# A decoder layer whose queries and keys are projected already transposed, with a new order of the attention steps and of the shared expert's steps

## The chip, the core and the metric

The kernel runs on one core of a Trainium2 chip. Its time is the time on the device in microseconds (us), the median of the runs; lower is better. The profile is one execution of the same program.

## What is computed

A layer of a decoder for 4 sequences of 1024 tokens, 256 numbers each. Three blocks follow each other, and each result is added to its input and normalised.

```
x = layernorm(x + self_attention(x))     # 16 heads of 64, segments of 128 tokens, 16 memory keys per head
x = layernorm(x + cross_attention(x))    # 16 heads of 16, 77 context rows
x = layernorm(x + experts(x))            # 8 experts, 2 per token, and a shared one; hidden size 352

# self_attention, for each segment of 128 tokens:
xn = x * rsqrt(mean(x * x)) * g
q, k, v = split(xn @ w_qkv.T)            # 3 * 16 heads * 64
q, k = rope(q), rope(k)                  # pairs (even, odd) of a head turned by an angle of the token
k, v = concat(memory_k, k), concat(memory_v, v)          # 144 keys per segment
p = softmax(q @ k.T / 8, causal within the segment)
out = (p @ v) @ w_out.T
```

## The kernel before, in words

All engines walk the same list of steps, ATTENTION, and each executes what it owns of a step. The list is written out by hand (BEFORE, and ORDER for each segment, lines 60 and following) and turned into steps by segment_steps. There are 32 segments of 128 tokens and 8 tiles of 4 segments. From the second tile on, the cross-attention and router of the tile before (LAYER) are mixed between the segment's steps by mixed(). The last tile's cross-attention is mixed with the shared expert, and behind it come the routed experts, two groups of 39 tiles of 128 pairs, and then the shared expert for tiles 4 to 7 with the weighted sums and final norms (shared_steps, combine_steps, expert_steps).

Letters of the steps, for segment n: x transposes one half of x (TensorE), and ACT and DVE write it as two f16 parts, high and low. p0 to p3 project 512 columns of queries or keys, tokens on the partitions, 6 matmuls each (high*high, high*low, low*high for two halves); p4 and p5 do the same for values. DVE multiplies p0 to p3 by cosine and sine from PSUM (L1230 to L1233; the angles are already multiplied by the reciprocal root of the token in step g, L1199), POOL adds the two parts (roped, L1044), r0 to r3 transpose the result by heads (L1116, 4 transposes each), and ACT copies it to q_transposed or k_transposed (L1349, L1353). s0 to s3 compute scores of four heads each in two banks of PSUM: two matmuls write the causal mask (L1128), then four heads are added, of 64 rows each (L1132). DVE takes the minimum (L1238), ACT the exponentials with their sums (L1361). n0 to n3 are the reciprocal (DVE) and the product with it (POOL, L1053 and L1055), t0 to t3 transpose the probabilities (L1139), and ACT copies them (L1371). m0 and m1 transpose those of the memory keys (L1143), a0 is the weighted sum of values (L1153 and L1162, two banks), and y0 and y1 are the halves of the output projection (L1171), which DVE adds to x. Capital letters in ORDER belong to the segment before.

Every step that writes PSUM takes the next of eight banks in a ring, in the order of the list (USE). TensorE waits before a step until the bank's use eight uses earlier is drained. The engines other than TensorE work through their own shares strictly in the order of the list.

An f32 matmul is two instructions of its kind in the trace (the 512 score matmuls are 1024), a transpose one.

In the last part, up is the gate and up projection of a third of the hidden size for a tile of 512 tokens (L1573), hi is its splitting into two f16 parts (L1745 ACT, L1660 DVE), down projects back for two blocks of 128 tokens (L1583), add adds the gathered values of the routed experts (DVE L1701; POOL gathers them, L1542), and fs, fr, fn are the statistics, root and scaling of the final norm (DVE, POOL, ACT L354).

At the start SP loads the gain, the identity and x; ACT's queue loads w_qkv in six chunks. When the last chunk has landed, SP loads eight small things (the masks, the memory values and keys), then w_out and the cross-attention's weights.

Of the kernel before, what the change touches and what calls it, by code (L numbers as in the profile page):

```python
# [7 lines left out]
F16 = mybir.dt.float16  # L8
# [39 lines left out]
RMS_SCALE = QKV_X * QKV_W  # L48
# [7 lines left out]
BEFORE = "w0 x0 x1 g w1 p0 w2 p1 w3 p2 r0 w4 p3 r1 w5 p4 r2 p5 r3 wo x0 x1".split()  # L56
ORDER = "g0 T2 s0 p0 n0 p1 T3 M1 s1 p2 r0 n1 A0 s2 t0 r1 p3 Y0 n2 t1 m0 s3 r2 p4 Y1 x0 n3 p5 x1 r3".split()


def segment_steps(s):  # L60


    if s < 0:
        first = True
        for step in BEFORE:
            kind, k = step[0], step[1:]
            if kind == "w":
                yield ("w", len(CHUNKS) if k == "o" else int(k))
            elif kind == "g":
                yield ("gain", 0)  # L70
            elif kind == "x":
                yield ("x", 0 if first else 1, int(k))
                first = first and k == "0"
            else:
                yield (kind, 0, int(k))
        return
    for step in ORDER:
        kind, k = step[0], int(step[1:])
        n = {"x": s + 2, "p": s + 1, "r": s + 1, "g": s + 1}.get(kind, s - 1 if kind.isupper() else s)
        if 0 <= n < SEGS:  # L80
            yield ("gain", n) if kind == "g" else (kind.lower(), n, k)
# [49 lines left out]
def attention_steps():  # L131

    work = [("load", 0), ("ss", 0, 0), ("ss", 0, 1), ("ss", 0, 2), ("ss", 0, 3)]
    for step in segment_steps(-1):
        work += [("sr", 0), step] if step[0] == "gain" else [step]
# [65 lines left out]
def expert_steps():  # L201
# [35 lines left out]
    while shared or ready:  # L237
# [13 lines left out]
AHEAD = 18  # L251
GATHERS = 4
USES = {kind: 1 for kind in "x p r t m y ck cv cb tx cq cs ca cw to co t2 cr kp".split()}
USES["a"] = USES["cs"] = USES["s"] = 2
# [628 lines left out]
def self_attention(nc, c):  # L883
# [6 lines left out]
    with ExitStack() as ctx:  # L890
# [24 lines left out]
        rope = sb("rope_tile", [P, 2, NB, 3, ROPE_HALF])  # L915
        rope_r = sb("rope_scaled", [P, 2, 3, ROPE_HALF])
        xT = sb("x_transposed_split", [P, 2, 2, KD, SEG], F16)
        rot_a = sb("rot_cos", [P, 2, 512])
        rot_b = sb("rot_sin", [P, 2, 512])
        roped = sb("roped", [P, 4, 8, DH])  # L920
        qT = sb("q_transposed", [P, 2, H // 2, SEG])
        kt = sb("k_transposed", [P, 2, H // 2, NK])
# [6 lines left out]
        pmT = sb("mem_probs_transposed", [P, 2, SEG])  # L929
        sums = sb("probs_sum", [P, H])  # L930
# [6 lines left out]
        rope_in = [sem("rope_in0"), sem("rope_in1")]  # L937
# [14 lines left out]
        s_rope = sem("rope_scaled_ready")  # L952
# [12 lines left out]
        SMALL = 16 * 8  # L965
# [4 lines left out]
        def _(sp):  # L970

            rw.credit(sp)
            sp.sem_inc(s_roped, 1)

            def load(T):

                if T >= 3:
                    sp.wait_ge(c.s_x2, NB * (T - 2))
                if T >= 2:
                    sp.wait_ge(s_rope, NB * (T - 1))  # L980
                    sp.sem_inc(c.s_wait, 1)
                sp.dma_start(c.xy[:, T % 3, :, :], x_d[rows(T), :].rearrange("(t p) d -> p t d", p=P)).then_inc(x_in[T % 3], 16)
                sp.dma_start(rope[:, T % 2, :, :, :], dram["rope"][rows(T), :, :].rearrange("(t p) c j -> p t c j", p=P)
                             ).then_inc(rope_in[T % 2], 16)
# [3 lines left out]
            load(0)  # L988
# [864 lines left out]
```

## Time and profile before

| | us |
|---|---|
| median of 3 runs | 1522.08 |
| lowest, highest | 1519.71, 1523.2 |
| the profiled execution's own time | 1529.66 |
| its span, first to last instruction | 1527.6 |
| TensorE busy (matmuls) | 1393.8 |
| ScalarE (ACT), VectorE (DVE), GpSimd (POOL) busy | 830.9, 827.7, 667.5 |

The busy time is the time in which at least one instruction of the engine is under way; for matmuls it contains the time in which a result runs through the array while the next one is fed, so a stretch in which TensorE is 97% busy may still have short gaps. "Granted clock" is the share of TensorE's full clock of 2.4 GHz; its lower level is 0.5. Times in the trace count from the start of the span.

### The profile page before, as it was taken

Reading aid. Unit: us, or ns where it says so; the run is one execution under the profiler, and the core shown is the slowest. Engines: PE = TensorE matmul, PEld = TensorE weight load, DVE = VectorE, ACT = ScalarE, POOL = GpSimd, SP = SyncE. Lnnn points to the kernel's source line nnn. Section 1 sums busy time; section 2 is a strip of 40 time slices with the busy share of each in tenths; the row PEclk is TensorE's granted clock in tenths of the full one; section 3 lists DMA queues with packets and bytes.
Section 4 is the critical chain, followed back from the end, with each engine's and each line's share of the span. In section 5 each row is a group of like instructions: output and inputs, shape, how many; then the busy total and the mean of one; then the engine's idle time right before and its main releaser. Section 6 shows DMA issues by size and latency. Waiting matters only on the chain. (4 is left out here: it accounts for less than half of the span.)

```text
span 1527.6 us, 30199 instructions
## 1 busy us (share of the span) xinstructions
PE 1393.8 (91%) x10360; PEld 992.4 (65%) x10360; DVE 827.7 (54%) x2103; ACT 830.9 (54%) x2365; POOL 667.5 (44%) x744
## 2 busy tenths in 40 slices
PE   3899999999999999989989999998988899999965
PEld 1566677677767667755766776685566677776633
DVE  4555564665655566475635657543543544555354
ACT  4566665765566666645646656654534344445422
POOL 2455564554464455445435545432641350431172
PEclk9999999999999999979998999999999999999987
DMA  7081101101300210110011002004752452453241
GB/s 209 1 274 46 42 22 54 35 22 42 101 21 21 69 42 22 54 37 22 21 54 35 21 32 74 12 1 135 247 173 67 151 182 83 138 159 111 90 128 55
DMA packets 100639, 118.59 MB, mean 78 GB/s; under 512 B 17942, under 2 KB 88899, under 8 KB 100496
## 3 DMA queue, kind: packets, MB, share of 16 engines
q1 hardware_dynamic: 80480, 75.80, 15.7%
q10 hardware_dynamic: 13872, 24.09, 4.8%
q0 software_dynamic: 6144, 16.79, 3.5%
q8 instruction: 91, 1.49, 0.4%
q14 instruction: 52, 0.43, 0.1%
HBM read 64.61 MB, written 52.04 MB: 76 GB/s over the span
## 5 line engine op out<-in xcount | busy, mean ns | idle before, releaser
L1110 PE MATMUL ps_work<-w_qkv_split,x_transposed_split 128*128 128x512 f16 x1152 | 287.7, 391 | 14.9 <-DVE x_transposed_split L1218 8.9
L1361 ACT ACTIVATE probs<-ps_work,score_bias 128x144 f32<-128x144 f32 x512 | 187.8, 380 | 148.9 <-DVE score_bias L1238 148.9
L1044 POOL TENSOR_TENSOR roped<-rot_cos,rot_sin 128x512 f32<-128x512 f32 x128 | 165.7, 1295 | 143.5 <-DVE rot_sin L1233 143.4
L1053 POOL TENSOR_TENSOR probs<-probs,sum_reciprocal 128x512 f32<-128x512 f32 x128 | 137.7, 1076 | 139.0 <-DVE sum_reciprocal L1246 138.9
L1110 PEld LDWEIGHTS ps_work<-w_qkv_split,x_transposed_split 128*128 128x128 f16 x1152 | 110.3, 100 | 134.8 <-issue 34.9
L1230 DVE TENSOR_TENSOR rot_cos<-ps_work,rope_scaled 128x512 f32<-128x512 f32 x128 | 87.7, 685 | 84.9 <-PE ps_work L1110 72.0
L1238 DVE TENSOR_REDUCE score_bias<-ps_work 128x2 f32<-128x288 f32 x256 | 104.4, 449 | 52.9 <-PE ps_work L1132 52.1
L1542 POOL DMA_INDIRECT x_scores<-values_by_expert,pair_place x64 | 63.7, 996 | 144.9 <-DMA values_by_expert<-pairs_out 98.1
L1646 DVE SCALAR_TENSOR_TENSOR silu_gate<-ps_m,silu_gate 128x352 f32<-128x352 f32 (+2 forms) x102 | 57.3, 562 | 117.2 <-PE ps_m L1610 71.7
L541 POOL TENSOR_TENSOR x_scores<-x_scores,x_max 128x1232 f32<-128x1232 f32 x32 | 72.0, 2249 | 99.5 <-DVE x_max L726 99.4
L1361 ACT ACTIVATION_READ_ACCUMULATOR probs<-ps_work,score_bias 128x1 f32 x512 | 104.7, 204 | 0.0
L1371 ACT COPY probs_transposed<-ps_work 128x512 f32<-128x512 f32 x128 | 76.1, 595 | 45.0 <-PE ps_work L1139 42.3
L1629 PE MATMUL ps_m<-w_down_split,x_then_y 128*128 (+1 forms) x702 | 90.5, 274 | 9.8 <-DVE pairs_transposed_split L1679 9.1
L1132 PE MATMUL ps_work<-k_transposed,q_transposed 64*128 64x144 f32 x1024 | 98.8, 312 | 0.0
L1171 PE MATMUL ps_work<-w_out_split,ads_out_transposed_split 128*128 128x256 f16 x768 | 97.3, 278 | 0.0
L1171 PEld LDWEIGHTS ps_work<-w_out_split,ads_out_transposed_split 128*128 128x128 f16 x768 | 76.5, 100 | 24.6 <-issue 4.5
L1610 PE MATMUL ps_m<-w_gate_split,pairs_transposed_split 128*128 x468 | 85.6, 320 | 6.5 <-ACT pairs_out L1771 5.9
L1732 ACT ACTIVATE silu_gate<-ps_m 128x352 f32<-128x352 f32 (+2 forms) x102 | 50.3, 494 | 75.6 <-PE ps_m L1610 39.9
L1132 PEld LDWEIGHTS ps_work<-k_transposed,q_transposed 64*128 64x128 f32 x1024 | 71.0, 188 | 31.0 <-issue 31.0
L1529 POOL DMA_INDIRECT tokens_by_expert<-x_to_scatter,pair_place x64 | 63.5, 992 | 57.9 <-DVE tile_expert L822 31.1
L1067 POOL TENSOR_TENSOR expert_weights_split<-expert_weights,expert_weights_split 128x768 f16<-128x768 f32 x27 | 44.4, 1644 | 99.8 <-ACT expert_weights L1335 99.8
L1610 PE MATMUL ps_m<-w_up_split,pairs_transposed_split 128*128 x468 | 85.0, 319 | 1.4 <-DVE x_then_y L1688 1.4
(224 smaller groups left out, 2989.9 us busy)
## 6 DMA issues: line engine op xcount, KB each, us to landing
expert_split<-expert_weights_split ACTq DMA_DIRECT2D x27, 384.0 KB, 2.6
tokens_by_expert<-zero_rows SPq DMA_DIRECT2D x2, 4992.0 KB, 26.0
x_then_y<-tokens_by_expert SPq DMA_DIRECT2D x78, 128.0 KB
values_by_expert<-pairs_out SPq DMA_DIRECT2D x78, 128.0 KB
x_then_y<-in_x SPq DMA_DIRECT2D x8, 512.0 KB, 4.0
x_rows<-x_heads_then_x SPq DMA_DIRECT2D x8, 512.0 KB, 4.9
x_split_rows<-x_transposed_split SPq DMA_DIRECT2D x8, 512.0 KB, 2.8
acc<-x_rows SPq DMA_DIRECT2D x8, 512.0 KB, 5.3
```

The source lines that it names most:

```text
L541: pool.tensor_tensor(x, x, bcast(c.mx[:, t % 2, :].rearrange("p (g h) -> p g h", g=KD), 3, NCTX), ALU.subtract).then_inc(c.s_sub, 1)
L1044: pool.tensor_tensor(roped[:, k, :, :].rearrange("p h (s j) -> p s h j", s=2), rot_a[:, k % 2, :].rearrange("p (s h j) -> p s h j", s=2, h=8),
L1053: pool.tensor_tensor(prob[:, heads, 0:SEG], prob[:, heads, 0:SEG], bcast(rc[:, heads], 2, SEG), ALU.mult).then_inc(s_norm, 1)
L1110: ins = pe.matmul(at, xT[:, s % 2, zx, h, :], wqkv[:, zw, h, ch * 512:(ch + 1) * 512], start=(h == 0 and z == 0), stop=(h == KD - 1 and z ...
L1132: ins = pe.matmul(out[z][:, p * NK:(p + 1) * NK], qT[half, cur, 2 * k + p, :], kt[half, cur, 2 * k + p, :], start=False, stop=(p == 1))
L1171: ins = pe.matmul(at[:, 0:D], oT[:, zo, 4 * k + j, :], wo[:, zw, 4 * (j // 2) + 2 * k + j % 2, :], start=(j == 0 and z == 0), stop=(j == 3 ...
L1230: dve.tensor_tensor(rot_a[:, k % 2, :].rearrange("p (q j) -> p q j", q=16), at.rearrange("p (q j) -> p q j", q=16), bcast(cos, 1, 16), ALU ...
L1238: dve.tensor_reduce(nm[:, 4 * k:4 * k + 4].rearrange("p (h z) -> p z h", z=2)[:, z, :], c.slot(use + z)[:, 0:2 * NK].rearrange("p (h k) -> ...
L1361: ins = act.activation(prob[:, head, :], c.slot(use + z)[:, p * NK:(p + 1) * NK], ACT.Exp, bias=nm[:, head:head + 1], scale=-1.0, accum_ou ...
L1371: act.copy(pT[:, 4 * k:4 * k + 4, :], at.rearrange("p (h t) -> p h t", h=4)).then_inc(drained, 1)
L1610: ins = pe.matmul(ps_m[:, u % 4, 0:I], xq[:, q % 2, zx, k, :], w_e, start=(k == 0 and p == 0), stop=(k == KD - 1 and p == 2))
L1629: ins = pe.matmul(at[:, 0:D], hQ[0:m, q % 2, zh, n * P:(n + 1) * P], w_t, start=(n == 0 and p == 0), stop=(n == len(IT) - 1 and p == 2))
```

## The change

Queries and keys are projected transposed: the weights are the stationary operand and 256 tokens (two segments, a pair) are the moving one. A step q0 to q7 gives, for one pair, 128 dimensions (32 for each of four heads) of the even and of the odd members in the two halves of a bank, in 12 matmuls of 256 columns. The angles are therefore transposed too: rope is loaded once at the start for one sequence, four times side by side, transposed in four steps c0 to c3, and kept. x is multiplied by its reciprocal root ahead of the transposition (step u, ACT) instead of the angles and the values. POOL's addition writes straight into q_rotated and k_rotated, so r0 to r3 and their copies are gone, as is step g. A score matmul now has 32 rows instead of 64 and a head needs two of them; four heads lie at the four places of 32 rows. A score step is two instead of four per segment, each takes four banks, and its second half on DVE and ACT is a step of its own, e.

In the list, EVEN and ODD segments differ: four q steps lie behind the first score step of each segment (q4 to q7 of the current pair in an even one, q0 to q3 of the next pair in an odd one), and a0 and y0 of the segment before lie in front of the second. In the last part two up steps run ahead of down, a down step waits for each third of the hidden size separately, and fn comes four pieces later. The excerpts follow in this order: the lists, SP's loads, POOL's and TensorE's share of q, the scores, DVE's share of q, ACT's u, and the last part.

```
-ORDER = "g0 T2 s0 p0 n0 p1 T3 M1 s1 p2 r0 n1 A0 s2 t0 r1 p3 Y0 n2 t1 m0 s3 r2 p4 Y1 x0 n3 p5 x1 r3".split()
+BEFORE = "c0 c1 c2 c3 u0 u1 w0 x0 x1 x2 x3 w1 q0 q1 w2 q2 w3 q3 w4 v0 w5 v1 wo".split()
+EVEN = "s0 q4 e0 q5 T2 M1 q6 T3 n0 q7 A0 n1 v0 Y0 s1 Y1 e1 t0 u0 v1 u1 t1 n2 m0 x0 x1 n3 x2 x3".split()
+ODD = "s0 q0 e0 q1 T2 M1 q2 T3 n0 q3 A0 n1 v0 Y0 s1 Y1 e1 t0 v1 t1 n2 m0 n3".split()
...
+            for u in range(2):
+                for r in range(4):
+                    sp.dma_start(rope[:, :, u, r, :], dram["rope"][0:TB * TT, u, :].rearrange("(n p) j -> p n j", p=P)).then_inc(s_angles, 16)
...
+                     *((kt[32 * e:32 * e + 32, r, u, :, SEG:NK],
+                        dram["mem_k"][DH * (e % 2) + 32 * u:DH * (e % 2) + 32 * u + 32, e // 2:H // 2:2, e % 2, :])
+                       for r in range(2) for u in range(2) for e in range(4))]
...
+                if kind == "q":
+                    pool.wait_ge(*rw.done(USE[step]))
+                    if r > 0:
+                        for e in range(4):
+                            pool.wait_ge(*rw.full(USE["s", 2 * r - 1, k // 4] + e))
+                    dst = (qT, kt)[k % 2][:, :, :, k // 2, 0:SEG]
...
+                if kind == "q":
+                    for u in range(2):
+                        cols = slice(first + u * 256, first + u * 256 + P)
                         for h in range(KD):
+                            for z, (zw, zx) in enumerate(PASSES):
+                                ins = pe.matmul(at[:, u * 256:(u + 1) * 256], wqkv[:, zw, h, cols], xT[:, r % 2, zx, h, :],
+                                                start=(u == 0 and h == 0 and z == 0), stop=(u == 1 and h == KD - 1 and z == 2))
...
+                    pe.wait_ge(s_roped, s // 2 * 8 + 4 * k + 4)
+                    out = [c.slot(use + e) for e in range(4)]
+                    for e in range(4):
+                        pe.matmul(out[e][:, 0:2 * NK], identb[:, :], cmask[:, :, :], start=True, stop=False)
+                    for j in range(2):
+                        for u in range(2):
+                            for e in range(4):
+                                own = slice(32 * e, 32 * e + 32)
+                                ins = pe.matmul(out[e][:, j * NK:(j + 1) * NK], qT[own, cur, u, 2 * k + j, :],
+                                                kt[own, cur, u, 2 * k + j, :], start=False, stop=(j == 1 and u == 1))
...
+                    dve.scalar_tensor_tensor(out=a, in0=t, scalar=scale, in1=bcast(cos, 1, 2), op0=ALU.mult, op1=ALU.mult)
+                    dve.scalar_tensor_tensor(out=b[:, 0], in0=t[:, 1], scalar=-scale, in1=sin, op0=ALU.mult, op1=ALU.mult)
+                    dve.scalar_tensor_tensor(out=b[:, 1], in0=t[:, 0], scalar=scale, in1=sin, op0=ALU.mult, op1=ALU.mult
...
+                if kind == "u":
+                    act.activation(xs[:, n % 2, :], c.xy[:, T % 3, b, :], ACT.Copy, scale=rstd[:, n:n + 1]).then_inc(s_xs, 1)
...
-    pieces = [[("up", tiles[0], 0)]]
+    pieces = [[("up", tiles[0], 0)], [("up", tiles[0], 1)]]
     for j in tiles:
-        pieces += [[("up", j, 1), ("hi", j, 0)], [("up", j, 2), ("hi", j, 1)],
-                   [("hi", j, 2)] + ([("split_rows", j + 2)] if j + 2 in tiles and j > 0 else [])]
-        pieces += ([[("up", j + 1, 0)]] if j != tiles[-1] else []) + [[("down", j, 0)], [("down", j, 1)]]
+        pieces += [[("up", j, 2), ("hi", j, 0)],
+                   [("hi", j, 1), ("hi", j, 2)] + ([("split_rows", j + 2)] if j + 2 in tiles and j > 0 else [])]
+        pieces += ([[("up", j + 1, 0)], [("up", j + 1, 1)]] if j != tiles[-1] else []) + [[("down", j, 0)], [("down", j, 1)]]
...
-            ready, norms = ready + norms[0:3], norms[3:]
+            ready, norms = ready + norms[0:2] + [[]] * LATE + norms[2:3], norms[3:]
...
                 if kind == "down":
-                    pe.wait_ge(s_hlo, LO["hi", j, len(IT) - 1] + 1)
-                    for t in (2 * u, 2 * u + 1):
-                        for n, (m0, m) in enumerate(IT):
+                    for n, (m0, m) in enumerate(IT):
+                        pe.wait_ge(s_hlo, LO["hi", j, n] + 1)
+                        for t in (2 * u, 2 * u + 1):
```

## Rows read from the trace of the kernel before

**Rows 1.** Stretches; busy us and (instructions) of each engine, granted clock, DMA.
```profile
50.00:1054.00 1004.00, 959.30 (x7443) 686.48 (x7441) 570.50 (x1512) 613.10 (x1888) 495.58 (x547) 0.97 0.14 46
1443.00:1528.00 85.00, 55.89 (x293) 32.69 (x290) 42.89 (x104) 22.23 (x41) 41.54 (x48) 0.84 0.29 90
```
**Rows 2.** TensorE in order of time, one segment without cross-attention; start, duration, instructions.
```profile
105.94 0.41 PE L1128 MATMUL ps_work<-causal_mask,identity_bf 128*128 128x288 bf16 x2 [0.53 <-ACT k_transposed L1349]
106.28 0.76 PE L1132 MATMUL ps_work<-k_transposed,q_transposed 64*128 64x144 f32 x8
106.97 2.76 PE L1110 MATMUL ps_work<-w_qkv_split,x_transposed_split 128*128 128x512 f16 x12
...
117.51 0.60 PE L1116 MATMUL ps_work<-identity,roped 128*128 128x128 f32 x4
117.95 1.46 PE L1110 MATMUL ps_work<-w_qkv_split,x_transposed_split 128*128 128x512 f16 x6
119.24 1.47 PE L1171 MATMUL ps_work<-w_out_split,ads_out_transposed_split 128*128 128x256 f16 x12
120.55 0.60 PE L1139 MATMUL ps_work<-identity,probs 128*128 128x128 f32 x4
...
128.30 0.41 PE L1128 MATMUL ps_work<-causal_mask,identity_bf 128*128 128x288 bf16 x2 [0.53 <-ACT k_transposed L1349]
```
**Rows 3.** Waits of TensorE from 50 to 1054 us; total, times, longest.
```profile
PE ps_work L1128 <- ACT k_transposed L1349: 9.6, 14, 1.8
```
**Rows 4.** Groups by line and shape; busy us, mean ns of one, idle before.
```profile
L1116 PE MATMUL ps_work<-identity,roped 128*128 128x128 f32 x512 | 80.1, 280 | 0.0
L629 PE MATMUL ps_work<-ctx_v_blocks,x_probs_transposed 128*128 128x136 f32 x560 | 70.5, 281 | 2.6 <-ACT x_probs_transposed L864 2.6
L1361 ACT ACTIVATE probs<-ps_work,score_bias 128x144 f32<-128x144 f32 x512 | 187.8, 380 | 148.9 <-DVE score_bias L1238 148.9
L1349 ACT COPY k_transposed<-ps_work 128x512 f32<-128x512 f32 x64 | 38.6, 602 | 6.5 <-PE ps_work L1116 6.5
L1230 DVE TENSOR_TENSOR rot_cos<-ps_work,rope_scaled 128x512 f32<-128x512 f32 x128 | 87.7, 685 | 84.9 <-PE ps_work L1110 72.0 <-issue 12.8
L1251 DVE SCALAR_TENSOR_TENSOR ads_out_transposed_split<-ps_work,ads_out_transposed_split 128x512 f16<-128x512 f32 x64 | 43.6, 691 | 64.1 <-ACT ads_out_transposed_split L1376 63.9
L1044 POOL TENSOR_TENSOR roped<-rot_cos,rot_sin 128x512 f32<-128x512 f32 x128 | 165.7, 1295 | 143.5 <-DVE rot_sin L1233 143.4
L1053 POOL TENSOR_TENSOR probs<-probs,sum_reciprocal 128x512 f32<-128x512 f32 x128 | 137.7, 1076 | 139.0 <-DVE sum_reciprocal L1246 138.9
```
**Rows 5.** The start in order of time, SP's queue, ACT and TensorE.
```profile
17.44 1.36 SPq L996 DMA_DIRECT2D mem_v_blocks<-in_mem_v  x2
...
37.01 1.92 ACT L1315 ACTIVATE w_out_split<-x_scores 128x2048 f16<-128x2048 f32 x1
...
41.71 0.64 PE L1128 MATMUL ps_work<-causal_mask,identity_bf 128*128 128x288 bf16 x2 [5.13 <-issue]
```
**Rows 6.** TensorE in order of time in the last part.
```profile
1457.50 5.63 PE L1583 MATMUL ps_m<-shared_down_split,hidden_shared 128*128 128x256 f16 x36 [3.67 <-DVE hidden_shared L1660]
...
1474.44 5.68 PE L1583 MATMUL ps_m<-shared_down_split,hidden_shared 128*128 128x256 f16 x36 [3.54 <-DVE hidden_shared L1660]
1485.28 2.74 PE L1573 MATMUL ps_m<-x_split_loaded,shared_gate_split 128*128 128x512 f16 x6 [5.15 <-ACT silu_gate L1732]
...
1496.96 5.78 PE L1583 MATMUL ps_m<-shared_down_split,hidden_shared 128*128 128x256 f16 x36 [2.44 <-DVE hidden_shared L1660]
...
1510.57 5.78 PE L1583 MATMUL ps_m<-shared_down_split,hidden_shared 128*128 128x256 f16 x36 [2.66 <-DVE hidden_shared L1660]
```
**Rows 7.** ACT and POOL in order of time in the last part.
```profile
1482.67 2.07 ACT L354 ACTIVATE out_tile<-acc,ln_final_shift,ln_final_rstd 128x256 f32<-128x256 f32 x4 [9.75 <-POOL ln_final_shift L347]
...
1449.08 0.95 POOL L1542 DMA_INDIRECT x_scores<-values_by_expert,pair_place  x1 [0.30 <-issue]
1450.33 0.95 POOL L1542 DMA_INDIRECT x_scores<-values_by_expert,pair_place  x1 [0.30 <-issue]
```

More of the change, by code:

```diff
@@ L133, in attention_steps @@
     work = [("load", 0), ("ss", 0, 0), ("ss", 0, 1), ("ss", 0, 2), ("ss", 0, 3)]
-    for step in segment_steps(-1):
-        work += [("sr", 0), step] if step[0] == "gain" else [step]
+    work += [("sr", 0)] + list(segment_steps(-1))
     own = []
@@ L1061, in _ @@
                     pool.wait_ge(s_sq, (T + 1) * NB)
-                    pool.tensor_scalar(rstd[:, own], ms[:, own], RMS_EPS * RMS_SCALE ** 2, None, ALU.add).then_inc(s_rms, 1)
+                    pool.tensor_scalar(rstd[:, own], ms[:, own], RMS_EPS, None, ALU.add).then_inc(s_rms, 1)
                     pool.wait_ge(s_rms, 2 * T + 1)
@@ L1232, in _ @@
[L1232 to L1239 removed]
+                    if i < 2:
+                        dve.wait_ge(*rw.done(USE["c", 0, TB * NB // 2 - 1]))
+                    else:
+                        dve.wait_ge(s_roped, i - 1)
@@ new lines, in _ @@
+                    dve.scalar_tensor_tensor(out=b[:, 1], in0=t[:, 0], scalar=scale, in1=sin, op0=ALU.mult, op1=ALU.mult
+                                             ).then_inc(drained, 1)
+                if kind in "se":
+                    s, k = step[1:]
+                    use = USE["s", s, k]
+                    for e in (0, 1) if kind == "s" else (2, 3):
+                        own = slice(8 * k + 4 * (e // 2), 8 * k + 4 * (e // 2) + 4)
+                        dve.wait_ge(*rw.full(use + e))
+                        dve.tensor_reduce(nm[:, own].rearrange("p (j q) -> p q j", j=2)[:, e % 2, :],
+                                          c.slot(use + e)[:, 0:2 * NK].rearrange("p (h k) -> p h k", h=2),
@@ L1338, in _ @@
                     act.wait_ge(*rw.full(use))
-                    act.activation(xT[:, n % 2, 0, k, :], at[:, 0:P], ACT.Copy, scale=QKV_X).then_inc(s_xhi, 1)
-                if kind == "p" and step[2] >= 4:
+                    act.activation(xT[:, n // 2 % 2, 0, k, n % 2 * SEG:n % 2 * SEG + SEG], at[:, 0:P], ACT.Copy, scale=QKV_X).then_inc(s_xhi, 1)
+                if kind == "c":
+                    k = step[2]
+                    act.wait_ge(*rw.full(use))
+                    act.activation(angles[:, :, 2 * k * SEG:(2 * k + 2) * SEG], at.rearrange("p (u t) -> p u t", u=2), ACT.Copy,
+                                   scale=1.0 / (QKV_X * QKV_W)).then_inc(drained, 1)
@@ new lines, in _ @@
+                if kind in "se":
+                    s, k = step[1:]
+                    use = USE["s", s, k]
+                    for e in (0, 1) if kind == "s" else (2, 3):
+                        act.wait_ge(s_bias, (s * 2 + k) * 4 + e + 1)
+                        for j in range(2):
+                            own = 8 * k + 4 * (e // 2) + 2 * j + e % 2
+                            ins = act.activation(prob[:, own, :], c.slot(use + e)[:, j * NK:(j + 1) * NK], ACT.Exp,
+                                                 bias=nm[:, own:own + 1], scale=-1.0, accum_out=sums[:, own:own + 1])
+                        ins.then_inc(rw.drained[(use + e) % c.slots], 1)
```

217 lines of the change are left out of this document (91 added, 126 removed).

## The prediction

> **What bounds the kernel now.** I read the busy times by stretch first [rows 1]: from 50 to 1054 us, the attention, TensorE is busy 959 of 1004 us, ACT 613, DVE 571, POOL 496. Nobody but TensorE is near its limit, on the average. An average hides waits, so the second view is TensorE in order of time over one segment without cross-attention in it [rows 2]: from mask to mask 128.30 - 105.94 = 22.36 us, each step starting where the one before ends; the only wait shown is 0.53 us, for the copy of the transposed keys. The list of waits says the same of the whole stretch: that copy is the largest, 9.6 us in 14 times [rows 3]. The reader is to see that what TensorE executes in the attention is its time, so an instruction taken from it is time gained, as long as the others keep up. The granted clock there is 0.97, which is 6% of the stretch at 1.2 GHz. The last 85 us are different: TensorE is busy 56 of them at a clock of 0.84 [rows 1], and four waits on hidden_shared and one on silu_gate stand in front of its steps [rows 6].
>
> **TensorE in the attention.** Removed: r0 to r3, 16 transposes per segment. Four of them take from 117.51 to 117.95, 0.44 us [rows 2]; 16 are 1.76 us.
>
> Projection: a p step of 6 matmuls over 512 columns takes 119.24 - 117.95 = 1.29 us; a q step is 12 over 256 columns, the form of the output projection, whose 12 take 120.55 - 119.24 = 1.31 us [rows 2]. A pair of segments has 8 q steps, so 4 per segment as before: +0.08 us. Values and x are unchanged.
>
> Scores: a step of four heads has 0.34 us from the first mask to the first score matmul and 0.69 us to the next step [rows 2], and 0.05 more when that step is a transposition (the first of these waits for the array to empty). Of these 1.08 us, two masks of 288 columns are 0.24 (at 1.29/6 for 512). Alone, 8 instructions of 144 columns would need 8 x 70.5/560 x 144/136 = 1.07 us by the f32 matmuls over 136 columns [rows 4], but all eight took 0.69: two of 64 rows run side by side. At the pace of the transposes (0.11 us for 128 columns) four such pairs are 0.49 us. So 1.08 - 0.24 - 0.49 = 0.35 us is emptying the array at the change to 64 rows and back. After the change, a step has four masks (0.48), 8 foursomes of 32 rows (8 x 0.122 = 0.98 if four run side by side) and one change there and back (0.35): 1.81 us, two per segment 3.62 against 4 x 1.08 = 4.32. That is -0.70 us.
>
> The trace shows two side by side and not four. Bounds: four abreast, as summed; or two, as shown, +0.98 us per step, 2 x 32 x 0.98 = +63 us in all. Nothing makes a foursome quicker than one matmul's columns, so there is no gain beyond the sum. I take four, because the pair came at no cost to either. A bound between is the rate at which instructions start: 72 loads and matmuls in 1.81 us is 25 ns each, where the q form now has 24 in 1.31 us, 55 ns each [rows 2]. No row shows TensorE that dense over a whole step, so I leave up to 0.25 us per step (16 us) open on the slow side.
> The Trainium skill ("TensorE: Matmul & The Clock Gate", Part 3, packing small matmuls) gives 3.07 times for four row tiles of 32 at 512 columns, not 4. By it a foursome would be 4/3.07 = 1.3 times as long, 0.29 us more per step and an estimated 19 us in all; the 64-row pairs above, by contrast, fit a full doubling.
>
> Sum per segment: -1.76 + 0.08 - 0.70 = -2.38 us, times 32 = -76 us. The bare segment would be 20.0 us.
>
> **Do the others keep up?** ACT loses four copies of 0.60 us (L1349, and the same for queries) per segment, 2.4 us, and gains u, at most such a copy, 0.4 to 0.6 us. DVE's rotation changes from tensor_tensor to scalar_tensor_tensor on the same elements: 0.685 against 0.691 us [rows 4], nothing; it loses step g. POOL's addition writes rows of 128 elements instead of 32: between 1.08 us (the product of the same size) and the present 1.30 [rows 4]; I take 1.2, which is nobody's limit. No engine gets more work, so the question is order.
>
> The place that I expect to be late is the first score step of an even segment. A score step takes four of the eight banks, and it needs the uses five to eight earlier drained, there t0, v1, t1 and m0. ACT does these in its order: the exponentials of s1 and e1 (8 x 0.367 = 2.9 us, 187.8/512 each [rows 4], starting about 0.6 us after s1 because of DVE's minimum and ending near 4.2 with the second pair's), then t0 0.6, u0 0.45, v1 0.6, u1 0.45, t1 0.6, m0 0.3, together 3.0: m0 drained 7.2 us after s1. TensorE has Y1 1.31, t0 0.44, v1 1.29, t1 0.44, m0 and four x 0.55 = 4.0 us to fill it, so 3.1 us of waiting in a bare segment. In an odd one s0 needs only s1's banks and Y1, ready at 4.2 against 3.6 us: 0.6. Mean 1.85, against some 0.6 now (the 0.53 of rows 2). The bare segments are four: +5 us. In the other 28 the cross-attention lies between the steps: a segment takes 1004/32 = 31.4 us, 9 more than a bare one, so about 0.36 us of TensorE per step of the segment, and over the 14 steps between s1 and s0 that is 5 us of cover; ACT's own share of it, by 613 against TensorE's 959 us, is 3.3. The wait falls to about 1.3 us in an even segment and to nothing in an odd one, 0.65 on the average. I take +0.3 us over now, x 28 = +8. If this cover were missing, it would be 28 x 1.25 = 35.
> The queue of POOL: its q additions wait for the last odd segment's scores, which are issued before them in TensorE's order, and s1 needs q7's addition. Behind q7 TensorE has A0 (3.0 us), v0 and Y0, 5.6 us; DVE and POOL need 1.5 + 1.3. Covered. T2 needs n2, eight us of TensorE later; covered.
>
> **The start.** The first scores begin at 41.71 us, behind ACT's splitting of w_out at 37.01 and DVE's behind it [rows 5]. Added in front: eight loads of rope with 1024 pieces each on SP's queue. Nearest is the memory values' load, also 1024 pieces, 1.36/2 = 0.68 us of SP for one [rows 5]: 5.4 us, and landing by some 13 us, where ACT was about to begin anyhow. c0 to c3 cost ACT 4 x 0.6 and u0, u1 0.9 us ahead of the first weights: 3.3. Twelve more small loads are about 6 us of SP, and with them w_out lands some 10 us later, still near where ACT needs it. Removed: four r steps and their copies. Between -2 and +8; I take +2.
>
> **The last part.** Each of four tiles has three up steps (6 x 1.29 = 7.8 us) and two down (5.5): 53 us in 85. The waits shown are 3.67, 3.54, 5.15, 2.44 and 2.66 = 17.5 us [rows 6]. The 5.15 is ACT, held 9.75 us by fn [rows 7]; four pieces later it is ready. The down waits are one ACT-DVE-ACT-DVE chain of some 3 to 4 us past the third up step, and now two up steps (5.2 us) lie over it; in the last tile, where none is left, two thirds of the first down's 2.75 us can go first, leaving 0.9 of 2.66. All of it would be 16. But DVE takes one add per piece and POOL starts a gather each 1.25 us [rows 7], two for an add: 16 adds take 40 us from about 1450 on, during which six pieces are 15 us, not 13.3. I take -10, between -4 and -17.
>
> **Sum.** -76 + 5 + 8 + 2 - 10 = -71 us. The profiled execution's own time is 1529.7, which would become 1458.7; the median of the runs is 7.6 below it, so 1522.1 - 71 = 1451.
>
> **Rivals.**
> A, more than the forecast, under 1430 us. The waits at s0 do not grow, the 5 + 8 + 2 fall away, the last part gives its 17, and less of the stretch is at the low clock: all 6% of 1004 us are at most 30 us of loss [rows 1]. 1522 - 76 - 17 - 10 = 1419. For it: ACT and DVE both have less to do. Against: gaps in front of s0 are new.
> B, instruction starts or half of the cover missing: 16 + 17 us on top, 1475 to 1500.
> C, two abreast instead of four: +63, 1514. Still faster, since r goes. Against it stands the clean doubling of the pair.
> D, slower than before. One mechanism: the score step's four banks wait for ACT, and the cross-attention's own work on ACT piles up in the gap instead of being spread. ACT has 613/32 = 19 us of work per segment, of which about 6 are the cross-attention's; if all 6 lie between s1 and m0, an even segment waits 3.1 + 6 = 9 us and 16 of them 146: 1522 - 76 - 10 + 2 + 146 = 1584. The change becomes slower from a wait of about 5.3 us per even segment on (84 us in 16). For it: the ring is in the list's order and ACT has no way round. Against: mixed() spreads the steps evenly.
>
> **How the numbers follow.** The forecast, 1430 to 1475, 0.57; A 0.16; B 0.14; C 0.05; D 0.05; nothing to tell from before 0.02, the rest 0.01. The range that leaves out C, D and A's far end is 1415 to 1495. A measurement of this kernel can tell 0.2%, 3 us, from no change. Faster by more 0.92, within 0.02, slower 0.06.
>
> **What would show it.** The score line with 32 rows: 2048 instructions whose busy time is about 97 us as now, at 1.8 us from first mask to next step; at C 160. L1116 gone. Segments without cross-attention 21 to 22 us apart. Waits of TensorE for ACT's copies in front of the mask matmuls in every second segment, 1 to 3 us. First scores at 42 to 46 us. In the last part no wait of 5 us at silu_gate, and 70 to 80 us instead of 85. The forecast is wrong if the foursomes take over 0.15 us each or if even segments wait over 3 us with cross-attention in them.

## The result, and the profile after

| | before | after |
|---|---|---|
| median of the runs, us | 1521.36 (4 runs) | 1553.25 (4 runs) |
| lowest, highest | 1519.71, 1523.2 | 1549.87, 1557.57 |
| span of the profiled execution | 1527.6 | 1555.7 |
| TensorE busy in the span | 1393.8 | 1346.1 |

The changed kernel is slower: 1.022 times the time before, 95% interval 1.0198 to 1.0243. I had forecast 1451. TensorE executes 48 us less and the span is 28 us longer, so the idle time of TensorE is what has to be found.

I cut each span at the first mask matmul of a segment's first score step. "Segments 1 to 4" has no cross-attention in it, "5 to 31" is from the 5th such step to the 32nd; "half clock" is the time at the granted level of 0.5 in segments 5 to 31. All in us, each from one profiled execution:

| | to first scores | segments 1 to 4 | 5 to 31 | half clock | to end of routed | last part | span |
|---|---|---|---|---|---|---|---|
| before | 41.7 | 86.6 | 894.3 | 58 | 420.6 | 84.4 | 1527.6 |
| after | 60.2 | 85.8 | 906.9 | 92 | 420.9 | 82.0 | 1555.7 |

So +18.5 at the start, -0.8, +12.6, +0.3 and -2.4.

The segments without cross-attention behave nearly as forecast. TensorE in order of time, the first row from the first segment, the others one whole segment, the third (start, duration, instructions; in brackets the idle time before the row and what ended it, where "issue" means nothing that the profile shows):

```profile
74.28 0.65 PE L1149 MATMUL ps_work<-causal_mask,identity_bf 128*128 128x288 bf16 x4 [3.37 <-POOL k_rotated L1054]
...
103.09 0.65 PE L1149 MATMUL ps_work<-causal_mask,identity_bf 128*128 128x288 bf16 x4 [0.42 <-issue]
103.67 1.26 PE L1154 MATMUL ps_work<-k_rotated,q_rotated 32*128 32x144 f32 x32
104.86 2.79 PE L1129 MATMUL ps_work<-x_transposed_split,w_qkv_split 128*128 128x256 f16 x24
...
116.80 0.65 PE L1149 MATMUL ps_work<-causal_mask,identity_bf 128*128 128x288 bf16 x4
117.38 1.26 PE L1154 MATMUL ps_work<-k_rotated,q_rotated 32*128 32x144 f32 x32
118.58 1.48 PE L1193 MATMUL ps_work<-w_out_split,ads_out_transposed_split 128*128 128x256 f16 x12
...
123.58 0.42 PE L1109 MATMUL ps_work<-identity,x_normed 128*128 128x128 f32 x2 [1.24 <-ACT x_normed L1370]
124.46 0.43 PE L1109 MATMUL ps_work<-identity,x_normed 128*128 128x128 f32 x2 [0.46 <-ACT x_normed L1370]
125.21 0.65 PE L1149 MATMUL ps_work<-causal_mask,identity_bf 128*128 128x288 bf16 x4 [0.32 <-ACT mem_probs_transposed L1389]
```

A score step takes 104.86 - 103.09 = 1.77 and 118.58 - 116.80 = 1.78 us; the four places of 32 rows run side by side at full pace. The segment is 125.21 - 103.09 = 22.1 us against 22.4 in [rows 2], with 2 us of new waits for ACT: 1.24 and 0.46 in front of x, for u's result, and 0.32 at the next scores. The segment is one whose own list has the x steps (EVEN), and the scores behind it are the first of the next, odd one. The 3.37 us, for POOL's share of k in the first segment, where no A0 and Y0 of a segment before lie in front of s1, happened once.

Segments 5 to 31, of after (a stretch; busy us and instructions of TensorE's matmuls, its weight loads, DVE, ACT and POOL, granted clock, DMA) and, below it, the same stretch before:

```profile
146.00:1052.90 906.90, 814.99 (x7653) 632.93 (x7654) 503.04 (x1332) 497.03 (x1565) 442.22 (x485) 0.95 0.11 36
```
```profile
128.30:1022.60 894.30, 856.48 (x6580) 612.48 (x6581) 515.55 (x1357) 544.14 (x1645) 445.44 (x483) 0.97 0.12 37
```

TensorE is idle 906.9 - 815.0 = 91.9 us where it was 894.3 - 856.5 = 37.8: +54. What it executes fell by 41.5 us, though 34 us more of it went at half clock, worth 17 us; at one clock that is an estimated 58 us less, near the forecast's 27 x 2.38 = 64. I use "at full clock" below for the length of the stretch less half of its time at half clock: 865 before, 861 after. That is an estimate: it counts the half-clock time as if TensorE were busy throughout it.

Whom does it wait for? Added up over all rows of TensorE's list of waits in this stretch, ACT ends 22.9 us before and 74.0 after; DVE 6.4 and 13.2. Of ACT's share, the waits that the exponentials (probs) end are 3.7 before and 37.7 after. The largest of after (total, times, longest):

```profile
PE ps_work L612 <- ACT probs L1383: 17.9, 11, 3.7
PE ps_work L1109 <- ACT x_normed L1370: 13.4, 6, 4.2
PE ps_work L632 <- ACT x_probs_transposed L867: 7.1, 8, 2.0
PE ps_work L592 <- ACT x_then_y L357: 6.6, 6, 2.2
PE ps_work L620 <- ACT probs L1383: 6.3, 5, 2.0
PE ps_work L1149 <- ACT probs L1383: 5.8, 6, 1.6
```

L612 and L620 are steps of the cross-attention, L1109 is x. ACT is busy 497 of 907 us there, 55%: it is late, not full. One place shows how. DVE, ACT and TensorE in order of time:

```profile
227.79 0.82 DVE L1257 TENSOR_REDUCE score_bias<-ps_work 128x2 f32<-128x288 f32 x2 [0.32 <-PE ps_work L1154]
229.77 0.42 DVE L1279 SCALAR_TENSOR_TENSOR x_then_y<-ps_work,x_then_y 128x256 f32<-128x256 f32 x1 [1.16 <-PE ps_work L1193]
230.12 0.81 DVE L1257 TENSOR_REDUCE score_bias<-ps_work 128x2 f32<-128x288 f32 x2
...
229.72 0.86 ACT L1353 ACTIVATE expert_weights_split<-expert_weights 128x768 f16<-128x768 f32 x1
230.46 0.85 ACT L1354 ACTIVATE expert_weights<-expert_weights 128x768 f32<-128x768 f32 x1
231.19 1.08 ACT L867 COPY x_probs_transposed<-ps_work 128x512 f32<-128x512 f32 x2
232.13 0.42 ACT L1383 ACTIVATE probs<-ps_work,score_bias 128x144 f32<-128x144 f32 x1
...
234.30 0.60 ACT L1370 ACTIVATE x_normed<-x_then_y,rms_reciprocal 128x256 f32<-128x256 f32 x1
...
226.51 1.26 PE L1154 MATMUL ps_work<-k_rotated,q_rotated 32*128 32x144 f32 x32
...
233.16 0.79 PE L612 MATMUL ps_work<-ctx_k_blocks,xq_transposed 64*128 64x308 f32 x4 [2.40 <-ACT probs L1383]
```

The scores are in their four banks at 227.8. The first pair of banks gets its minimum at 227.79. The second half of the score step, e1, is a step of its own and the list has Y1 in front of it: DVE sits idle 1.16 us for Y1's matmuls, adds them, and only then takes e1's minimum. ACT meanwhile does what the list has between s1 and e1, a weight split and two copies of the cross-attention, and starts e1's exponentials at 232.13. L612, which needs a bank of that score step, waits 2.40 us. Of the step's four banks, the first two are read by 229.9, and the other two, which no other step can use meanwhile, only by 233.7, 6 us after the scores.

The idle times seem to cost clock too. TensorE in order of time, then the windows before and after the fall:

```profile
208.12 0.30 PE L1165 MATMUL ps_work<-identity,mem_probs 128*128 128x128 f32 x1 [0.21 <-POOL mem_probs L1064]
210.44 0.63 PE L620 MATMUL ps_work<-identity,x_scores 128*128 128x128 f32 x4 [2.02 <-ACT probs L1383]
211.08 2.11 PE L1129 MATMUL ps_work<-x_transposed_split,w_qkv_split 128*128 128x256 f16 x12
```
```profile
208.00:211.80 3.80, 1.65 (x12) 1.21 (x13) 3.06 (x6) 2.34 (x11) 3.80 (x3) 1.00 0.23 81
211.80:215.20 3.40, 3.40 (x19) 3.03 (x17) 1.44 (x4) 1.21 (x3) 1.37 (x2) 0.50 0.00 0
```

TensorE was busy 1.65 of 3.80 us, and the next 3.4 us went at 1.2 GHz although it was never idle in them. From 60 to 1060 us there are 16 such stretches, 3.4 to 17.1 us long, and each begins in an idle time of 0.9 us or more, or at most 2.5 us behind one. That is not a rule for each of them: some 25 other idle times of that length in the same stretch have no fall in them or behind them. The Trainium skill ("TensorE: Matmul & The Clock Gate", the part on a second failure mode of the clock) tells of a kernel that cycles through PSUM banks, whose TensorE goes back and forth between the two clocks because of short idle times between its groups of matmuls. The trace agrees in that the clock goes back and forth here too, and more with more idle time: 58 us at half clock before, 92 after. That the idle times are the cause is read from where the falls lie; no run changed them alone.

The start. SP's queue, TensorE, ACT and DVE:

```profile
2.60 15.83 SPq L992 DMA_DIRECT2D probs_transposed<-in_rope  x8
...
22.33 10.31 SPq L1001 DMA_DIRECT2D k_rotated<-in_mem_k  x16
...
21.68 2.58 PE L1114 MATMUL ps_work<-identity,probs_transposed 128*128 128x128 f32 x11 [21.68 <-DMA probs_transposed<-in_rope]
...
48.90 0.60 ACT L1374 ACTIVATE values<-ps_work 128x512 f32<-128x512 f32 x1 [15.39 <-PE ps_work L1138]
49.39 1.32 ACT L1330 ACTIVATE w_qkv_split<-xq_transposed,rms_gain_scaled 128x512 f16<-128x512 f32 x2
55.06 0.60 ACT L1374 ACTIVATE values<-ps_work 128x512 f32<-128x512 f32 x1 [4.35 <-PE ps_work L1138]
55.56 1.90 ACT L1334 ACTIVATE w_out_split<-x_scores 128x2048 f16<-128x2048 f32 x1
...
57.49 2.29 DVE L1225 SCALAR_TENSOR_TENSOR w_out_split<-x_scores,w_out_split 128x2048 f16<-128x2048 f32 x1 [5.33 <-ACT w_out_split L1334]
```

The eight loads of rope take 15.83 us on SP's queue, 1.98 on the average but from 0.51 (the first) to 4.44 (the last), and the transpositions wait for the last one until 21.68. c0, and with it everything that the list has behind c0 on ACT, weights included, begins then. The second loss is at the end: the copy of v0 stands ahead of the last chunk's splitting and that of v1 ahead of w_out's. ACT idles 15.39 and 4.35 us in front of them.

The last part took 82 us, not 75.

### The profile page after: what moved, and what is told of

The parts are those of the page before. It is cut to its first block and busy times, and to the rows that moved or that the text cites. A ratio compares the mean times of both kernels' runs of the same rounds, so it can differ in the third digit from the quotient of the medians.

```text
span 1555.7 us, 32752 instructions
## 1 busy us (share of the span) xinstructions
PE 1346.1 (87%) x11656; PEld 1020.2 (66%) x11656; DVE 810.8 (52%) x2071; ACT 776.7 (50%) x2273; POOL 662.2 (43%) x744
## 3 DMA queue, kind: packets, MB, share of 16 engines
q8 instruction: 101, 1.65, 0.4%
## 5 line engine op out<-in xcount | busy, mean ns | idle before, releaser
L1129 PE MATMUL ps_work<-x_transposed_split,w_qkv_split 128*128 128x256 f16 x1536 | 198.7, 283 | 7.0 <-DVE x_transposed_split L1233 5.2
L1061 POOL TENSOR_TENSOR probs<-probs,sum_reciprocal 128x512 f32<-128x512 f32 x128 | 133.1, 1040 | 157.3 <-DVE sum_reciprocal L1265 157.2
L1129 PEld LDWEIGHTS ps_work<-x_transposed_split,w_qkv_split 128*128 128x128 f16 x1536 | 152.7, 102 | 41.4 <-issue 14.2
L1247 DVE SCALAR_TENSOR_TENSOR rot_cos<-ps_work,cos_sin_by_token 128x512 f32<-128x512 f32 x128 | 88.1, 688 | 114.8 <-PE ps_work L1129 114.5
L1054 POOL TENSOR_TENSOR q_rotated<-rot_cos,rot_sin 128x512 f32<-128x512 f32 x64 | 81.6, 1275 | 147.2 <-DVE rot_sin L1249 147.2
L1564 POOL DMA_INDIRECT x_scores<-values_by_expert,pair_place x64 | 63.5, 992 | 141.3 <-DMA values_by_expert<-pairs_out 96.7
L1669 DVE SCALAR_TENSOR_TENSOR silu_gate<-ps_m,silu_gate 128x352 f32<-128x352 f32 (+2 forms) x102 | 57.2, 562 | 102.8 <-PE ps_m L1633 67.2
L1138 PE MATMUL ps_work<-w_qkv_split,x_transposed_split 128*128 128x512 f16 x384 | 97.9, 393 | 13.2 <-DVE w_qkv_split L1221 11.9
L1054 POOL TENSOR_TENSOR k_rotated<-rot_cos,rot_sin 128x512 f32<-128x512 f32 x64 | 82.5, 1288 | 44.2 <-DVE rot_sin L1249 44.2
L1154 PE MATMUL ps_work<-k_rotated,q_rotated 32*128 32x144 f32 x2048 | 87.8, 312 | 0.0
L1398 ACT ACTIVATE ads_out_transposed_split<-ps_work 128x512 f16<-128x512 f32 x64 | 38.2, 597 | 98.9 <-PE ps_work L1184 98.9
L1193 PEld LDWEIGHTS ps_work<-w_out_split,ads_out_transposed_split 128*128 128x128 f16 x768 | 73.1, 98 | 21.6 <-issue 5.4
```

Of the source, the lines that this page charges most:

```text
L1054: pool.tensor_tensor(dst.rearrange("p b u t -> p u b t"), rot_a[:, at, :].rearrange("p (u b t) -> p u b t", u=2, b=2), rot_b[:, at, :].rea ...
L1061: pool.tensor_tensor(prob[:, heads, 0:SEG], prob[:, heads, 0:SEG], bcast(rc[:, heads], 2, SEG), ALU.mult).then_inc(s_norm, 1)
L1129: ins = pe.matmul(at[:, u * 256:(u + 1) * 256], wqkv[:, zw, h, cols], xT[:, r % 2, zx, h, :], start=(u == 0 and h == 0 and z == 0), stop=( ...
L1138: ins = pe.matmul(at, xT[:, s // 2 % 2, zx, h, own], wqkv[:, zw, h, (4 + k) * 512:(5 + k) * 512], start=(h == 0 and z == 0), stop=(h == KD ...
L1154: ins = pe.matmul(out[e][:, j * NK:(j + 1) * NK], qT[own, cur, u, 2 * k + j, :], kt[own, cur, u, 2 * k + j, :], start=False, stop=(j == 1 ...
L1193: ins = pe.matmul(at[:, 0:D], oT[:, zo, 4 * k + j, :], wo[:, zw, 4 * (j // 2) + 2 * k + j % 2, :], start=(j == 0 and z == 0), stop=(j == 3 ...
```

## The experiments

Theories at the outset. H: the foreign steps that the list has between s1 and e1, and between e1 and the next s0, hold back exponentials or u, and through the ring TensorE. Q: the place of the four q steps in one lump behind s0 makes the scores wait. Each kernel was timed beside the kernel before, in three groups (its median was 1518.3 to 1519.2 us in them, 1521.36 beside the changed kernel), so across groups the ratios are the better comparison. The table has all of them; "ACT" is the sum of TensorE's waits that ACT ended in segments 5 to 31.

| kernel | time | ratio to before, 95% | first scores | 5 to 31 | half clock | at full clock | ACT |
|---|---|---|---|---|---|---|---|
| before | 1518.3 to 1519.2 | 1 | 41.7 | 894.3 | 58 | 865 | 22.9 |
| changed | 1553.25 | 1.022 (1.0198 to 1.0243) | 60.2 | 906.9 | 92 | 861 | 74.0 |
| 1: e behind s | 1547.63 | 1.0185 (1.015 to 1.0221) | 59.3 | 898.7 | 85 | 856 | 57.6 |
| 2: u ahead of s1 | 1531.97 | 1.0088 (1.0054 to 1.0122) | 60.0 | 879.1 | 58 | 850 | 57.2 |
| 1 + 2 | 1517.38 | 0.9986 (0.9974 to 0.9999) | 59.4 | 866.6 | 55 | 839 | 31.3 |
| 3: rope in one load | 1550.11 | 1.0188 (1.0143 to 1.0232) | 49.5 | 907.3 | 92 | 861 | 74.2 |
| 1 + 2 + 3 | 1507.95 | 0.9941 (0.9919 to 0.9963) | 50.5 | 857.3 | 38 | 838 | 30.6 |
| 1 + 2 + 3 + 4: weights ahead of values | 1497.35 | 0.987 (0.983 to 0.991) | 40.8 | 859.6 | 41 | 839 | 31.9 |
| q spread out | 1570.63 | 1.0348 (1.0308 to 1.0388) | 59.7 | 918.4 | 109 | 864 | 75.8 |
| 1 + 2 + 3, q spread out | 1512.44 | 0.9952 (0.9931 to 0.9973) | 49.4 | 869.6 | 72 | 834 | 35.3 |
| 1 to 4, weight split earlier | 1501.53 | 0.988 (0.9857 to 0.9904) | 40.8 | 864.8 | 61 | 834 | 25.5 |
| 1 to 4, last part as before | 1497.97 | 0.9865 (0.9847 to 0.9883) | 40.1 | 863.1 | 48 | 839 | 31.5 |
| before, last part changed | 1519.87 | 0.9999 (0.9979 to 1.002) | 41.4 | 891.5 | 51 | 866 | 23.8 |

The attention's list is the same in the first and last row, and in the rows "1 + 2", "1 + 2 + 3", "1 to 4" and "1 to 4, last part as before"; in each set the length at full clock agrees within 1 us, though the length itself differs by up to 9.

**1. e directly behind its s, nothing between them.**

```
+        steps = [two for step in steps if step[0] != "e" for two in ([step, ("e",) + step[1:]] if step[0] == "s" else [step])]
```
(and the same pairing inside the pieces that mixed() spreads)

> The changed kernel with each e step directly behind its s step on DVE and ACT, and nothing of the cross-attention between the two. Theory H (the gain of the attention is lost because foreign steps stand between s and e in the order of DVE and ACT, and two of eight banks stay taken): TensorE's waits for the exponentials, 37 us in the attention of the changed kernel, mostly go; 1553 becomes 1520 to 1530. Rival U (the normalised x comes late, 17 us of waits) and rival L (the low clock: 92 us of half-clock time between the fifth and the last segment against 58 before): the time stays within 5 us of 1553.

Measured 5.6 us off the changed kernel's time, 8 off segments 5 to 31, with intervals that overlap. ACT's waits fell by 16 us, but others took part of their place: L633 for x_probs_transposed now 16.1 us, u's still 10.6. So H alone, which said 1520 to 1530, is refuted: most of those waits had another one behind them.

**2. u0 and u1 in front of s1.**

```
-EVEN = "... n1 v0 Y0 s1 Y1 e1 t0 u0 v1 u1 t1 n2 ..."
+EVEN = "... n1 v0 u0 Y0 u1 s1 Y1 e1 t0 v1 t1 n2 ..."
```

> The changed kernel with the two u steps in front of the second score step instead of behind it. Rival U: the 17 us of TensorE's waits for x_normed go, 1536 to 1540. Theory H: ACT has the same work in front of the transposes, since the exponentials and not u are what is late; it gains 0 to 6 us. Rival L: nothing.

Measured 21 us off, 28 in segments 5 to 31, 17 of it by the clock (92 to 58 us at half). Of the three repairs made alone it is the largest. At full clock it is 11 us; the rest is clock, of which part can be chance, as the half-clock time of one list differed by up to 17 us between profiles. Theory H (0 to 6 us) falls as the sole cause here too. u is 0.5 us of ACT that reads only x; behind the exponentials it came up to 4.2 us late for the transposition of x.

**3. rope as one load, laid out four times side by side on the host.** One load with pieces of 1 KB instead of eight with pieces of 128 bytes.

```
-            for u in range(2):
-                for r in range(4):
-                    sp.dma_start(rope[:, :, u, r, :], dram["rope"][0:TB * TT, u, :]...
+            sp.dma_start(pT..., dram["rope4"].rearrange("(n p) c -> p n c", p=P)).then_inc(s_angles, 16)
```

> The changed kernel with the angles laid out four times side by side by the host and loaded in one transfer of 1024 pieces of 1 KB instead of eight of 1024 pieces of 128 B. If the eight loads' issue (15.8 us of SP's queue) set the start, the angles land near 9 us instead of 21.7, the first scores begin 8 to 11 us earlier and the time falls by as much, to 1542 to 1545. If instead the chain of w4, v0, w5, v1 and w_out sets it, the first scores move by less than 4 us.

The transpositions of the angles begin at 10.88 instead of 21.68 and the first scores at 49.5, 10.7 us sooner. The time gained 3 us, within the interval; between "1 + 2" and "1 + 2 + 3", which differ by this load alone, it gained 9.4 between the medians and 7 by the ratios (0.9986 to 0.9941, intervals apart). Why less arrived in the first case isn't settled.

**The changed last part alone, in the kernel before.**

> The kernel before with the changed last part alone (two up steps ahead, down by thirds, fn four pieces later). By the changed kernel's trace the last part is 81.8 us against 84.3: 2.5 us faster than before, 1518 to 1520. If the add and gather order were not what holds it there, but something carried over from the attention, up to 10 us faster.

No difference that the interval (0.2% either way, 3 us) can show, and a last part of 81.5 against 84.4 us in single profiles.

**1 + 2 + 3.**

> The three repairs together: e directly behind s, u in front of the second scores, the angles in one load. Alone they gave -5.6, -21 and -3 us. If they close different gaps the sum holds: 1523. If e and u repair the same gap (ACT's backlog between the second scores and the next first ones), it stays at 1528 to 1532.

Measured 1508, below both forecasts: the three together gave more than the sum of the three alone. The run of "1 + 2" below tells which of them did it.

**1 + 2 + 3 + 4,** the last weights split ahead of the first values:

```
-BEFORE = "... w2 q2 w3 q3 w4 v0 w5 v1 wo"
+BEFORE = "... w2 q2 w3 w4 w5 q3 wo v0 v1"
```

> The same, and at the start the splitting of the last weights and of w_out in front of the first values. If the chain of w4, v0, w5, v1 and w_out sets the first scores once the angles are early, they begin at 42 to 45 us instead of 49.5 and the time falls by 4 to 7 us. If the loads set it, by less than 2.

First scores at 40.8, a us ahead of the kernel before, and 1497 us, 10.6 less than without this step where 4 to 7 were expected, and faster than the kernel before by 1.3% (interval 0.9 to 1.7).

**q spread out,** 3 behind an even s0, 3 behind an odd, 2 behind an odd s1, alone and with 1 + 2 + 3:

```
-ODD = "s0 q0 e0 q1 T2 M1 q2 T3 n0 q3 A0 n1 v0 Y0 s1 Y1 e1 t0 v1 t1 n2 m0 n3"
+ODD = "s0 q0 e0 q1 T2 M1 q2 T3 n0 A0 n1 v0 Y0 s1 q3 e1 Y1 t0 q4 v1 t1 n2 m0 n3"
```

> The changed kernel with only that other place of the q steps. Theory Q: 1533 to 1543. If u alone is what is late, more work in front of it behind the second scores covers it too: the same. Theory L: 1550 to 1556.

> The first of this set with the q steps spread: three behind the first scores of an odd segment, two behind its second, three behind the first of an even one (TensorE's instructions are the same). Theory Q (four projections behind each first score step leave TensorE little to do behind the second, where ACT is late): 10 to 20 us faster than with four. Theory L (the order of q doesn't matter, the clock does): within 4 us.

Theory Q falls: spreading them cost 17 us alone and did not help with the repairs. At full clock the second is 5 us shorter than with q in a lump (834 against 838), but it has 34 us more at half clock.

**1 + 2 alone.** The step from "1 + 2 + 3" back to this tells whether the two repairs or the start made the attention shorter.

> The changed kernel with two repairs alone: e directly behind its s with nothing between them, and u0, u1 in front of s1. The first one alone gave -8 us in the part with cross-attention in it, the second -28, and together with the rope load as one transfer the part had lost 50. Theory (the two work together: one removes what lies between the halves of a score step, the other what lies between s1 and the next s0, and each alone only moves the wait to the other place): the load of rope has no share in it, the part from the 5th to the 32nd segment's first scores is 855 to 862 us here too, first scores stay at 60, span about 1509, time 1507 to 1518. Rival (effects add, and the rest came from the earlier start or from where transfers fell): the part is about 871, time 1525.

The time, 1517, is the theory's; the part, 866.6, lies between its 862 and the rival's 871. The lengths are 866.6 and 857.3, at full clock 839 and 838: the load has no share in it, the 9 us are clock. The two repairs give 22 us at full clock together against 5 and 11 alone, and 43 us of ACT's waits against 16 and 17. In the ratio it is 0.0234 against 0.0035 + 0.0132, a surplus of 10 us, about as large as the four intervals taken together, so shown by the waits rather than by the times. ACT's waits, TensorE's list, with 1 + 2 + 3, where L612 and u no longer lead:

```profile
PE ps_work L633 <- ACT x_probs_transposed L868: 8.8, 8, 1.4
PE ps_work L668 <- DVE chosen_before L800: 5.7, 1, 5.7
PE ps_work L651 <- issue: 5.7, 3, 2.1
PE ps_work L660 <- ACT x_heads_then_x L358: 5.3, 18, 0.9
```
```profile
131.60:988.90 857.30, 793.83 (x7649) 617.01 (x7650) 491.01 (x1332) 493.57 (x1566) 444.77 (x487) 0.98 0.12 38
```

The second is the same stretch as a window: idle 857.3 - 793.8 = 63.5 us where the changed kernel has 91.9. And a segment without cross-attention, in the same kernel:

```profile
112.26 0.65 PE L1149 MATMUL ps_work<-causal_mask,identity_bf 128*128 128x288 bf16 x4 [1.26 <-ACT mem_probs_transposed L1389]
...
114.04 2.79 PE L1129 MATMUL ps_work<-x_transposed_split,w_qkv_split 128*128 128x256 f16 x24
```

Here is the wait that I had forecast, at the first score step behind an even segment's m0 and x: 1.26 us, where the forecast had 3.1. (The forecast calls it the first score step of an even segment; by its banks it is that of the odd one behind it.) The four such segments take 81.1 us, 20.3 each.

**1 to 4, and an expert's weight split (1.7 us of ACT) eight steps earlier.**

> The kernel with both repairs, the rope load in one and the earlier start (1497), and one more edit: ScalarE's two 0.85 us passes that split an expert's weights are put eight steps further forward in the segment's list, behind s0's own work, where they stood in front of s1's exponentials. Theory (whatever ScalarE has in front of the exponentials of the second score step is paid by TensorE): 21 segments with up to 1.3 us each gained, 10 to 25 us off the part with cross-attention (860), time 1475 to 1490. Rival (with the two repairs made, ScalarE catches up before the next score step, or the passes now delay the copies behind s0): within 4 us of 1497.

ACT's waits fell from 31.9 to 25.5 us and the length at full clock from 839 to 834, but there were 61 us at half clock instead of 41, and the time is 4 us longer, within the intervals. The theory's 10 to 25 us were too many.

**1 to 4, with the last part as before.**

> The kernel with both repairs, the rope load in one and the earlier start (1497), with the last part's list and down matmuls as in the kernel before. Theory (the last part is bound by the additions on VectorE, the change there is worth nothing wherever it stands): last part 82 to 84.5 us, time 1497 to 1500. Rival (it was worth its ten us only once the attention no longer leaves anything behind): last part above 88, time 1505 or more.

1497.97 against 1497.35. Neither timed comparison shows a gain; the profiles have the last part 2 to 3 us shorter with the change (81.5 and 82 against 84), which lies within the intervals.

## Why the prediction was wrong

The forecast was -71 us; the span grew by 28. The 99 us between them: 69 in segments 5 to 31 (forecast 27 x -2.38 + 8 = -56, measured +12.6), 16.5 at the start, 7.6 in the last part, 3.7 in segments 1 to 4 (-4.5, measured -0.8), and some 2.5 from the 32nd segment to the end of the routed experts (-2.38, measured +0.3).

- **What TensorE executes:** right within some 10%. A score step is 1.77 to 1.79 us for 1.81 forecast, the transposes are gone, the 2048 instructions of 32 rows are busy 87.8 us (97 forecast). 58 of 64 us of work went from segments 5 to 31. The Trainium skill ("TensorE: Matmul & The Clock Gate", Part 3, packing small matmuls) has 3.07 for four row tiles at 512 columns, by which a step would be an estimated 2.1 us; the trace, at 144 columns, shows the full four.
- **Segments 1 to 4:** 21.45 us each for 21.2. ACT is late behind an even segment's s1, as forecast, but TensorE pays most of it in front of x (1.24 + 0.46 us) and not at the scores (0.32), and one wait of 3.37 us for POOL, which I had put as covered, is in the sum. So the near hit of the number is in part luck.
- **The step that failed: "the cross-attention lies between the steps and covers 5 us".** I took it for cover, TensorE work that lets ACT catch up, and gave ACT's own share of it 3.3 us, spread evenly. It is also a user of the same ring and the same two queues. Its first step behind a score step waits for that step's banks (L612, L620), and its copies stand ahead of e1's exponentials. So 54 us of idle time came where I had put 8. The runs with 1 and 2 took 27 to 28 of them back without touching a matmul, and the waits that the exponentials end fell from 37.7 to 9.2 us (3.7 before). That half is shown by experiment; the other half is open, below.
- **The late place:** I looked only in front of s0. Of after's waits in segments 5 to 31 the mask matmuls have 5.8 us for exponentials; x (13.4) and the cross-attention's scores (17.9) have more. I had counted u as ACT's work and not as something that TensorE waits for 2 to 4 us later.
- **"Less of the stretch is at the low clock"** (rival A) had the wrong sign: 92 us, not below 58, an estimated 17 us of time. The sum had no term for the clock.
- **The start:** I took +2 within -2 to +8, and it was +18.5. One term was mis-sized: 0.68 us for a load of 1024 pieces from [rows 5], 5.4 for the eight, which took 15.8. The first of them took 0.51 and the last 4.44, so the size of the pieces, the same in all eight, does not give the time of one; why the queue was held up no run shows. A second was missing: the new order's values ahead of weights, which run 4 showed to be worth 10 us.
- **The last part:** -10 forecast, -2.4 in the profile, no gain shown in two timed comparisons. The waits did move: there is none above 2.75 us, but now TensorE waits for DVE's additions as well. I had named that limit and then taken two thirds of the gain.

```profile
1496.36 1.46 PE L1595 MATMUL ps_m<-x_split_loaded,shared_gate_split 128*128 128x512 f16 x6 [0.85 <-DVE acc L1695]
1498.78 1.47 PE L1595 MATMUL ps_m<-x_split_loaded,shared_up_split 128*128 128x512 f16 x6 [0.97 <-DVE acc L1695]
...
1523.34 1.49 PE L1605 MATMUL ps_m<-shared_down_split,hidden_shared 128*128 128x256 f16 x12 [2.00 <-DVE hidden_shared L1683]
1527.57 4.02 PE L1605 MATMUL ps_m<-shared_down_split,hidden_shared 128*128 128x256 f16 x18 [2.75 <-DVE silu_gate L1669]
```

Rival D, to which I gave 5 in 100, had the mechanism (ACT's backlog behind s1, through the ring) but alone in front of s0 and with a price that had to reach 84 us to decide. The actual loss is that mechanism at 54 us of idle time, in other places, with the clock and the start on top. I dismissed it with "mixed() spreads the steps evenly": evenly spread means that some always lie between the halves.

Open: TensorE is still idle 63.5 us in segments 5 to 31 with the repairs, 26 more than before, in many small waits of which no row leads. By the engine that ended them, ACT has 8 us more than before, DVE 9, POOL 5 and "issue" 2, so ACT's order is no longer the main part of what is left. The stretch from the 32nd segment's scores to the end of the routed experts is 429 to 432 us with 1 + 2, against 417 to 424 in the other kernels; 5 us of that lie between that segment's two score steps (16.6 us against 11.6 in the changed kernel), 3.1 of them an idle time in front of the cross-attention's output projection; the rest wasn't traced.

## What to carry to other kernels

When instructions leave the busiest engine, cost the waits by walking the in-order list of the engines that free its buffers: between the write of a bank and the instruction that drains it, count every step of every other stage on that engine, and don't count another stage as cover if it draws on the same ring. Put the drain directly behind the fill, and anything that needs no result of the stage (here u) ahead of it. Idle times of TensorE can be followed by a stretch at half clock (here 34 us more of it with 54 us more idle), so gaps may be dearer than they look in the list of waits.

## What the runs showed of the hardware

Four matmuls at the four places of 32 rows run abreast at the pace of one: 32 instructions of 144 columns, with four masks in front, in 1.77 us. SP's queue took 0.51 us for the first of eight loads of 1024 pieces of 128 bytes at the start, and 0.51 for the same angles in one load of 1024 pieces of 1 KB; but the eight, beside ScalarE's loads of the weights, took 15.83 us together, the last 4.44. So equal loads can differ ninefold, and the size of the pieces alone does not give the time of one. Of the single profiles of one attention list, the time at half clock differed by up to 17 us (38 to 55) and the length by 9, so a change of some us in a stretch should be read at full clock or over several runs.
